# Perceiver attention: one ring of three PSUM banks for turned probabilities and turned reciprocals, and row maxima issued ahead of the copies

### Which function is being tuned?

```python
def _L2_xattn_ref(image_embeds, latents, ln1_g, ln1_b, ln2_g, ln2_b, Wq, Wkv, Wo):
    x = layer_norm(image_embeds, ln1_g, ln1_b)
    l = layer_norm(latents, ln2_g, ln2_b)
    q = l @ Wq
    kv = jnp.concatenate([x, l], axis=1) @ Wkv
    k, v = jnp.split(kv, 2, axis=-1)
    q, k, v = (to_heads(q), to_heads(k), to_heads(v))          # 16 heads of 64
    scale = 1.0 / np.sqrt(np.sqrt(DIM_HEAD))
    w = jnp.einsum('bhqd,bhkd->bhqk', q * scale, k * scale)
    w = jax.nn.softmax(w.astype(jnp.float32), axis=-1).astype(q.dtype)
    out = jnp.einsum('bhqk,bhkd->bhqd', w, v)
    return out.transpose(0, 2, 1, 3).reshape(B, S_lat, INNER) @ Wo
...
x = x + jnp.tanh(g_xattn[2]) * _L2_xattn_ref(ctx_1024, _layernorm(x, axis=-1), ...)
```

### Which lines change?

Banks 4, 5 and 7 become one ring. Each unit takes two places of it, first one for its last two pieces (copied by ACT), then one for its first three (copied by DVE); the turned reciprocals of a pair take a place behind unit 3 and behind unit 11 of a turn, with one place left unused so that the parity holds. Before PE writes to a place it waits until the place three before it has been read, by ACT's copy, by DVE's copy or by the division. On DVE the maximum of u + 2 is issued ahead of the copy of u, and so is the division.

```diff
--- before.py
+++ after.py
@@ -1641,6 +1641,17 @@
             banks = ps[:, u % 2 * 2:u % 2 * 2 + 2, :].rearrange("p j n -> p (j n)")
             return banks[:, KEYS_AT + first:KEYS_AT + end]
 
+        TURNED_BANKS = (4, 5, 7)
+        INVERSE_AT = {8: 3, 26: PU + 3}
+        PLACES = 2 * U + 4
+
+        def place_of(u):
+
+            return 2 * u + 2 * sum(u > after for after in INVERSE_AT.values())
+
+        def turned_bank(place):
+            return ps[:, TURNED_BANKS[place % 3], :]
+
         def turned_place(u):
 
             i, j = u // 2 % 2, u % 2
@@ -1804,20 +1815,33 @@
                                                        stop=(part == 1))
                         ins.then_inc(scored, 1)
 
-                    def turn_probs(turn, u):
+                    def bank_free(turn, place, first):
+
+                        before = place - 3
+                        if before < 0:
+                            if first:
+                                return
+                            turn, before, first = turn - 1, before + PLACES, False
+                        if before in INVERSE_AT and not (first and before == 8):
+                            pair = 2 * turn + (0 if before == 26 else -1)
+                            hold(pe, divided, 1 + b * HP + pair + 1)
+                        elif before in INVERSE_AT or before - 1 in INVERSE_AT:
+                            bank_free(turn, before, first)
+                        else:
+                            u = [v for v in range(U) if place_of(v) <= before][-1]
+                            hold(pe, dve_took if before % 2 else act_took, 1 + b * BU + turn * U + u + 1)
+
+                    def turn_probs(turn, u, first):
                         n = b * BU + turn * U + u
                         hold(pe, expd, 2 + n + 1)
-
-                        hold(pe, dve_took, n + 1)
-                        for c in range(CH):
-                            if c == SPLIT:
-                                hold(pe, act_took, n + 1)
-                            bank = 4 if c < SPLIT else 5
-                            at = (c if c < SPLIT else c - SPLIT) * P
-                            rows = P if c < NT else CTX
-                            ins = nc.tensor.transpose(ps[0:rows, bank, at:at + P], probs[:, u % 2, c * P:c * P + rows], k.ident[:])
-                            if c == SPLIT - 1 or c == CH - 1:
-                                ins.then_inc(turned, 1)
+                        for chunks, place in ((range(SPLIT, CH), place_of(u)), (range(SPLIT), place_of(u) + 1)):
+                            bank_free(turn, place, first)
+                            for c in chunks:
+                                at = (c - chunks[0]) * P
+                                rows = P if c < NT else CTX
+                                ins = nc.tensor.transpose(turned_bank(place)[0:rows, at:at + P], probs[:, u % 2, c * P:c * P + rows],
+                                                          k.ident[:])
+                            ins.then_inc(turned, 1)
 
                     def sums(turn, quad, chunks):
                         pair, i = quad // PQ, quad % PQ
@@ -1841,12 +1865,14 @@
                         if CH - 1 in chunks:
                             ins.then_inc(summed, 1)
 
-                    def turn_inverse(turn, pair):
+                    def turn_inverse(turn, pair, last=False):
                         hold(pe, widened, b * HP + turn * 2 + pair + 1)
-
-                        hold(pe, divided, b * HP + turn * 2 + pair + 1)
+                        if pair == 0:
+                            bank_free(turn, 26, False)
+                        elif not last:
+                            bank_free(turn + 1, 8, False)
                         for i in range(NT):
-                            ins = nc.tensor.transpose(ps[:, 7, i * P:(i + 1) * P],
+                            ins = nc.tensor.transpose(turned_bank((26, 8)[pair])[:, i * P:(i + 1) * P],
                                                       inverse_wide[:, pair, i].rearrange("p j d -> p (j d)"), k.ident[:])
                         ins.then_inc(inverse_turned, 1)
 
@@ -1862,7 +1888,7 @@
                     def body(turn, first, last):
                         for u in range(U):
                             ahead(scores, turn, u + 2, last)
-                            turn_probs(turn, u)
+                            turn_probs(turn, u, first)
                             if u >= 4:
                                 sums(turn, u // 4 - 1, SUMMED[u % 4])
                             elif not first:
@@ -1873,7 +1899,7 @@
                                 turn_inverse(turn - 1, 1)
                         if last:
                             sums(turn, QUADS - 1, range(CH))
-                            turn_inverse(turn, 1)
+                            turn_inverse(turn, 1, last)
 
                     turns(pe, body)
 
@@ -1924,12 +1950,13 @@
                                              accum_out=total[:, pair, i, j:j + 1]).then_inc(expd, 1)
 
                     def copy_last(turn, u):
-                        hold(act, turned, 4 + 2 * (b * BU + turn * U + u + 1))
+                        hold(act, turned, 4 + 2 * (b * BU + turn * U + u) + 1)
 
                         hold(act, summed, QUADS - 1 + b * (BU // 4) + turn * QUADS + u // 4)
                         out = turned_place(u)
                         nc.scalar.copy(out[:, SPLIT:CH, :],
-                                       ps[:, 5, 0:(CH - SPLIT) * P].rearrange("p (c n) -> p c n", n=P)).then_inc(act_took, 1)
+                                       turned_bank(place_of(u))[:, 0:(CH - SPLIT) * P].rearrange("p (c n) -> p c n",
+                                                                                                 n=P)).then_inc(act_took, 1)
 
                     def take_sums(turn, pair):
                         hold(act, summed, QUADS + b * (BU // 4) + turn * QUADS + (pair + 1) * PQ)
@@ -1988,11 +2015,12 @@
                         nc.vector.tensor_reduce(neg_max[:, u % 2:u % 2 + 1], S(u), AX.X, ALU.max, negate=True).then_inc(maxed, 1)
 
                     def copy_first(turn, u):
-                        hold(dve, turned, 4 + 2 * (b * BU + turn * U + u) + 1)
+                        hold(dve, turned, 4 + 2 * (b * BU + turn * U + u + 1))
 
                         hold(dve, summed, QUADS - 1 + b * (BU // 4) + turn * QUADS + u // 4)
                         nc.vector.tensor_copy(turned_place(u)[:, 0:SPLIT, :],
-                                              ps[:, 4, 0:SPLIT * P].rearrange("p (c n) -> p c n", n=P)).then_inc(dve_took, 1)
+                                              turned_bank(place_of(u) + 1)[:, 0:SPLIT * P].rearrange("p (c n) -> p c n",
+                                                                                                     n=P)).then_inc(dve_took, 1)
 
                     def invert(turn, pair):
                         hold(dve, expd, 2 + b * BU + turn * U + (pair + 1) * PU)
@@ -2002,21 +2030,21 @@
                         hold(dve, taken, 1 + b * HP + turn * 2 + pair + 1)
                         hold(dve, inverse_turned, b * HP + turn * 2 + pair + 1)
                         out = heads_outT[:, bass.ds(turn * 2 + pair, 1), :].rearrange("p o n -> p (o n)")
-                        nc.vector.tensor_tensor(out, out, ps[:, 7, :], ALU.mult).then_inc(divided, 1)
+                        nc.vector.tensor_tensor(out, out, turned_bank((26, 8)[pair]), ALU.mult).then_inc(divided, 1)
 
                     row_max(0, 0)
                     row_max(0, 1)
 
                     def body(turn, first, last):
                         for u in range(U):
-                            copy_first(turn, u)
                             ahead(row_max, turn, u + 2, last)
-                            if u % PU == PU - 1:
-                                invert(turn, u // PU)
                             if u == PU + 4:
                                 divide(turn, 0)
                             elif u == 4 and not first:
                                 divide(turn - 1, 1)
+                            copy_first(turn, u)
+                            if u % PU == PU - 1:
+                                invert(turn, u // PU)
                         if last:
                             divide(turn, 1)
```

### What did one profiled run look like?

One profiled execution on the slowest core, in us unless ns is written; L12 is line 12 of the kernel. 1 busy time (PEld: TensorE's weight loads), 2 busy tenths in 40 slices (PEclk: granted clock), 3 DMA queues, 4 the chain that ended last, 5 costly groups with the idle time before them and its releaser, 6 DMA issues. The chain is left out here.

```text
span 2295.6 us, 44891 instructions
## 1 busy us (share of the span) xinstructions
PE 1946.1 (85%) x13183; PEld 1393.2 (61%) x13183; DVE 1461.1 (64%) x3168; ACT 1215.5 (53%) x2234; POOL 550.9 (24%) x440
## 2 busy tenths in 40 slices
PE   5589798677888787998998998996897788769998
PEld 4467555577787783775775775775554333257776
DVE  5533576499999985665665665665888888641111
ACT  4223364155555555775775775772574477723332
POOL 2100111365555542332332332331113000000000
PEclk9789898699999998999999999997998799979999
DMA  3200000000000000000000000001000000000000
GB/s 109 85 1 0 0 1 1 0 1 1 0 0 0 0 1 1 2 1 2 2 1 2 2 1 2 2 1 74 1 0 0 1 1 1 1 1 1 0 0 18
DMA packets 8565, 18.19 MB, mean 8 GB/s; under 512 B 1307, under 2 KB 5855, under 8 KB 7647
## 3 DMA queue, kind: packets, MB, share of 16 engines
q1 hardware_dynamic: 8415, 16.34, 1.9%
HBM read 15.29 MB, written 1.05 MB: 7 GB/s over the span
## 5 line engine op out<-in xcount | busy, mean ns | idle before, releaser
L1421 PE MATMUL ps<-l1f_diagonal,l1f_chosen 128*128 128x128 f32 x2048 | 266.5, 293 | 87.4 <-DVE l1f_chosen L1540 87.4
L1421 PEld LDWEIGHTS ps<-l1f_diagonal,l1f_chosen 128*128 128x128 f32 x2048 | 257.1, 208 | 104.7 <-issue 88.4
L1540 DVE SCALAR_TENSOR_TENSOR l1f_chosen<-l1f_sums,l1f_top,l1f_chosen 128x1024 f32<-128x1024 f32 x128 | 269.5, 2146 | 3.7 <-issue 1.9
L1385 POOL TENSOR_TENSOR l1f_sums<-l1f_sim 128x2048 f32<-128x2048 f32 x64 | 239.1, 3738 | 120.2 <-DVE l1f_chosen L1540 114.3
L1994 DVE COPY l2x_probsT<-ps 128x384 f32<-128x384 f32 x256 | 142.7, 557 | 189.9 <-PE ps L1818 187.9
L1923 ACT ACTIVATE product_keys<-ps,l2x_neg_max 128x589 f32<-128x589 f32 x256 | 192.9, 754 | 110.6 <-DVE l2x_neg_max L1988 55.0
L1988 DVE TENSOR_REDUCE l2x_neg_max<-ps 128x1 f32<-128x589 f32 x256 | 194.4, 761 | 11.1 <-PE ps L1802 11.1
L682 PE MATMUL ps<-XNT,early_experts 128*128 x384 | 180.0, 605 | 13.9 <-PEq L674 13.9
L1818 PE MATMUL ps<-ident,product_keys 128*128 128x128 f32 (+1 forms) x1280 | 182.4, 273 | 5.9 <-DVE l2x_probsT L1994 3.4
L1727 POOL TENSOR_TENSOR l2x_q_low<-early_experts,l2x_q_high 64x512 fp32r<-64x512 f32 x128 | 162.9, 1272 | 88.1 <-ACT l2x_q_high L1897 73.1
L2313 DVE TENSOR_REDUCE l3f_neg_max<-ps 128x1 f32<-128x512 f32 x256 | 159.8, 683 | 35.8 <-PE ps L2224 35.8
(11 more groups left out here) (397 smaller groups left out, 3601.1 us busy)
## 6 DMA issues: line engine op xcount, KB each, us to landing
early_experts<-in_l0f_w SPq DMA_DIRECT2D x2, 1024.0 KB
early_experts<-in_l3f_w SPq DMA_DIRECT2D x1, 2048.0 KB, 7.3
product_keys<-in_l3f_w SPq DMA_DIRECT2D x1, 2048.0 KB, 11.8
product_keys<-in_l1f_wq SPq DMA_DIRECT2D x1, 1024.0 KB, 7.3
product_keys<-in_l1f_wqT SPq DMA_DIRECT2D x1, 1024.0 KB, 9.0
out<-X SPq DMA_DIRECT2D x1, 1024.0 KB, 4.5
w_l1f_downT<-in_l1f_downT SPq DMA_DIRECT2D x1, 512.0 KB, 10.1
w_l1f_up<-in_l1f_up SPq DMA_DIRECT2D x1, 512.0 KB, 10.8
```

The lines of the kernel that those rows point to most:

```text
L1385: nc.gpsimd.tensor_tensor(sums[:, p].rearrange("p h (i j) -> p h i j", i=K), sim[:, slot, h:h + 2, :].unsqueeze(3).broadcast_to([P, 2, K, K]),
L1421: ins = nc.tensor.matmul(turned_banks(slot)[:, c * P:(c + 1) * P], chosen[:, p, h % 2, c * P:(c + 1) * P], diagonal[:, slot, h, :], start= ...
L1540: ins = nc.vector.scalar_tensor_tensor(out=chosen[:, p, h, :], in0=sums[:, p, h, :], scalar=top[:, slot, 2 * p + h, TOP - 1:TOP], in1=chos ...
```

### What were the times without the change?

| what | value |
|---|---|
| time, median of 3 runs | 2298.76 us |
| the profiled execution: its own time, and its span | 2297.36 us, 2295.6 us |
| granted TensorE clock, mean over the span | 0.932 |
| PE busy | 1946.1 us (85%) |
| DVE busy | 1461.1 us (64%) |
| ACT busy | 1215.5 us (53%) |
| L1923 exponentials, ACT | x256, 192.9 us, mean 754 ns, 110.6 us idle before them |
| L1988 row maxima, DVE | x256, 194.4 us, mean 761 ns |
| L1994 copies of the first three pieces, DVE | x256, 142.7 us, mean 557 ns, 189.9 us idle before them |
| L1818 transposes of the probabilities, PE | x1280, 182.4 us |
| L1802 scores, PE | x512, 136.2 us, 32.2 us idle before them |

### What happened to the run time?

About level: a run takes 0.5% more time than it did.

The changed kernel takes 2310.45 us (median of 5 runs, 2307.67 to 2314.19) against 2298.76 us before (median of 5 runs, 2295.3 to 2307.69): ratio 1.005, 95% interval 1.0033 to 1.0067. Run once more beside the kernel before, it took 2308.9 against 2300.08 us: ratio 1.0033, interval 1.002 to 1.0046. The profiled execution took 2312.28 us, its span is 2310.5 us. PE's busy time is unchanged, 1946.2 us after and 1946.1 us before; what changed is where PE waits.

The account below looks back on a forecast made before the run. PE was taken to set the pace, with short waits for exponentials; 44 us lost to the shared bank less 38 won from maxima first made it 6 us slower, 2303 us, with 2283 to 2324 in 8 of 10 cases.

Parts of the forecast that it names:

- within 0.5%: Whole kernel: time stays within 0.5% of the kernel before, chance 0.45; faster by more 0.25, slower by more 0.30.
- 38 us won: Attention stage: PE's waits for maxima behind copies, 48 us over 32 pairs, vanish, less 0.3 us per pair kept by ACT.
- 44 us lost: Fifth unit of a pair: PE waits 1.57 us for the shared bank, in 28 of the 32 pairs.
- That PE loses its time waiting for maxima behind copies, and wins it back: Attention stage: PE waits about 1.5 us per pair for maxima behind copies; maxima first wins some 38 us.
- a third gain in the second unit: Second unit of a pair, where ACT also copies queries: a wait of about 0.5 us, assumed.
- 0.3 us per pair: Units with query copies: ACT, fullest there, keeps 0.3 us per pair of the gain.
- the shared bank: Fifth unit: first three pieces wait for the reciprocals' bank until the division ends; PE continues at 2.42 instead of 0.85 us.
- the three terms that were named: Fifth unit, from score start: about 1.0 us until scores are there, 0.68 to the division's start, 0.68 for the division.
- The step from maximum to division: Fifth unit, DVE: 0.68 us to the division's start behind the maximum (1314.88 to 1315.56).
- The sum: Attention stage: 44 us lost less 38 won, 6 us slower, giving 2303 us.
- The strongest way to a slower kernel: Units with query copies: ACT becomes the limit, about 1.9 us each, keeps 0.8 us of each pair's gain; 2319 us.
- cover other waits: Fifth unit: the new wait may partly cover waits PE would have had anyway, against a slower kernel; no size given.

### Why was the prediction nearly right?

The forecast was 2303 us, with 2283 to 2324 as the range and "within 0.5%" as the likeliest case: 38 us won, 44 us lost. Measured were 2310.45 us, and 2308.9 when it was run again: inside the range, 0.51% and 0.38% slower than before, on either side of the edge of the likeliest case. The main cause of the outcome is a new wait of PE that takes back more than the shorter waits for the exponentials give: 28 times, in the fifth of the eight units of a head pair (a unit is one head and 128 queries), PE cannot turn the first three pieces, since their bank still holds the turned reciprocals until DVE has finished the maximum and then the division. The trace shows 34.5 us of it. With nothing changed but the division issued ahead of that maximum, the wait fell to 12.4 us and the kernel to 2286.0 us, 0.5% faster than before the change.

**That PE loses its time waiting for maxima behind copies, and wins it back: right.** With the maxima ahead, PE's wait for exponentials fell from 30.3 to 14.0 us, and the idle time of its weight loads ahead of the scores from 95.7 to 68.3 us, 27.4 us. The short waits ahead of the transposes also shrank. The source views of the transposes, before and then after, give the idle time ahead of the weight loads as "issue":

```profile
L1818 PEld LDWEIGHTS ps<-ident,product_keys x1280: 137/141/148, 911.9 to 1559.5; 128*128 128x128 f32 x146, 128*77 128x77 f32 x37
...
  issue: 14.1, 36
```

```profile
L1842 PEld LDWEIGHTS ps<-ident,product_keys x1280: 137/141/204, 918.9 to 1572.5; 128*128 128x128 f32 x147, 128*77 128x77 f32 x36
...
  issue: 49.0, 64
```

Of the 49.0 us, 40.2 stand ahead of the three pieces that wait for the division (28 waits, each between 1.13 and 1.67 us, 1.43 on average); the remaining 8.8 were 14.1 before. So by idle time some 27.4 + 5.3 = 33 us were won. The distances between the starts of PE's scores, which is what the forecast reckoned in, give 37 us, where it had 38. That the total fits so well is partly luck. The forecast took the gains of one pair, 0.49 us in the sixth unit and 0.46 in the first, for all 32 pairs, and a third gain in the second unit without a row. Measured over all pairs the sixth unit won 0.49 us, but only 28 times, the first 0.27 and the second 0.30 on average, and the third, fourth, seventh and eighth, which were not in the sum, won 5 us together. ACT keeps a little more than the 0.3 us per pair that was left to it: 14.0 us over 32 pairs, 0.44 each.

**That the shared bank costs 1.57 us in 28 of the pairs, 44 us: right in kind and number, and near in size.** Worked out was that PE would go on 2.42 us after the start of the scores (the three terms that were named, 1.0, 0.68 and 0.68, make 2.36). In the pair whose fifth unit starts its scores at 1305.29 it was 2.61 us: 0.89 to the maximum, 0.88 to the division, 0.69 for it and 0.15 to PE's next piece. The step from maximum to division was the term that was too small. What the wait cost depends on what is counted: PE's own idle time is 34.5 us, that of its weight loads 40.2, and the distance between score starts in the fifth units grew from 2.28 to 3.72 us on average, 46 us over 32 pairs. The PSUM page of the Trainium skill, "PSUM — Partial Sum Buffer", section "PSUM bank collisions raise a hardware error", says that two engines must not be on the same bank and quadrant at once, whatever columns they use. By that rule no column of the bank could be written while DVE read it; the traces only show PE starting at 1307.90, behind the division's end at 1307.75, and no run here lets the two overlap.

**The sum: 6 us lost in the stage, measured 6.7 us** (693.9 to 700.6, and 700.5 in the second trace). That it fits to a microsecond is luck: between the first and the last scores of the four batches 46 us were lost and 37 won, 8.8 us net by the exact starts, and 2.1 us came back ahead of the first and behind the last scores of the batches, which the forecast did not look at.

**What failed is the step from the stage to the kernel.** The forecast moved the whole time by the stage's difference alone. The medians moved by 11.7 and 8.8 us, 2 to 5 us more than the stage. In the first pair of traces 6.5 us lie ahead of the stage and 1.7 behind it, in code that did not change; ahead of it the granted clock was lower at 400 to 410 us (0.63 against 0.84) and the product-key sums began 4.9 us later. Whether this belongs to the changed program or to chance isn't settled: runs of the same kernel reach from 2304.56 to 2314.25 us, and two other kernels with the same ring, in which only the order of DVE differed, entered the stage at 878.8 and 878.3 us, as the kernel before did (878.4).

**The strongest way to a slower kernel was ACT as the limit; it didn't come.** PE's wait for exponentials is 14.0 us in the whole stage, less than half of the 30.3 us before. The new wait did not cover other waits either: when the division ahead of the maximum shortened it by 22.1 us, the stage became shorter by 19.8.

**No part of the change that was run alone helps.** With the maxima ahead but two banks as before, the stage took 703.2 us, since PE waited 30.8 us for copies that now stood behind the maxima. With the last two pieces turned first and nothing else, it took 708.7 us. With the ring and the copies still ahead of the maxima (and the division ahead of both), it took 737.5 us. Of all that was run, only the ring with the maxima first and the division ahead of them is shorter than before, 680.8 against 693.9 us.

### What carries over to other kernels?

When a buffer joins a ring, look for its slowest reader and for what that reader's engine does before it: the price of sharing is that engine's order, not the length of the read alone. Here one maximum ahead of a division made the difference between 0.5% faster and 0.3 to 0.5% slower. And where an engine serves two chains, putting one ahead moves the wait to the other: with the maxima ahead of the copies and the old banks, PE's waits for exponentials fell from 30.3 to 6.1 us and those for copies rose from 3.4 to 30.8.

### What did the runs show that was not expected?

The order in which PE turns the pieces of one unit, with the same banks and the same work, is worth 14.8 us in the stage (708.7 against 693.9), where the copy ahead of the maximum belongs to the pieces turned last; 10.9 us of it are longer waits of PE for exponentials.

A stage whose code is the same began up to 8.4 us later (886.8 against 878.4 us) with the granted clock in a stretch of short matmuls at 0.63 or 0.53 instead of 0.84 (400 to 410 us), before anything of the change had run. Not all of it falls there: in the trace with 8.4 us, 2.4 were there by 140 us. A difference of that size between two kernels has to be looked for by stages before it is put down to the change.

With the division issued ahead of the maximum, DVE's own copy of the unit before ended later than ACT's hand-over of the sums in all 28 cases (1289.99 against 1289.92 us in one). So the division came 0.80 us sooner on average, not the 1.25 expected.

The stretches that hold the new waits grew by more than PE's idle time in them. In the changed kernel the fifth units grew by 46 us with 34.5 us of waits for the division; with the old banks and the maxima first, the first, third, fifth and seventh units grew by 39 us with 30.8 us of waits for copies. A cost read from the waits alone is too small here; the distance between two starts on PE shows the whole.
